# Shared expert woven into the last attention half, tokens scattered straight from their buffer, two experts loaded ahead, in a post-norm decoder layer with a mixture of experts

**Profiler page.** One profiled execution on the slowest core, in us unless ns is written; L12 is line 12 of the kernel. 1 busy time (PEld: TensorE's weight loads), 2 busy tenths in 40 slices (PEclk: granted clock), 3 DMA queues, 4 the chain that ended last, 5 costly groups with the idle time before them and its releaser, 6 DMA issues. The chain is left out here.

```text
span 839.8 us, 15299 instructions
## 1 busy us (share of the span) xinstructions
PE 763.3 (91%) x4874; PEld 579.8 (69%) x4875; DVE 405.6 (48%) x801; ACT 348.2 (41%) x907; POOL 247.5 (29%) x266
## 2 busy tenths in 40 slices
PE   7889999999999999955999989999999999999970
PEld 5767676876877676534999966776766766767750
DVE  3677878889788766125855532122221221222213
ACT  1233655465556635615543303334334334343324
POOL 5780220342052012023377711121221221222223
PEclk9988999999999999976999999999999999999985
DMA  9954140504323340008422175621212212212116
GB/s 299 217 145 79 26 142 6 101 28 115 60 43 102 114 79 5 1 1 313 171 75 75 70 189 181 171 31 31 37 26 37 31 31 37 31 31 37 21 18 206
DMA packets 60486, 71.72 MB, mean 85 GB/s; under 512 B 15264, under 2 KB 49952, under 8 KB 59552
## 3 DMA queue, kind: packets, MB, share of 16 engines
q1 hardware_dynamic: 53296, 61.88, 27.4%
q0 software_dynamic: 7152, 9.34, 6.9%
HBM read 45.57 MB, written 25.11 MB: 84 GB/s over the span
## 5 line engine op out<-in xcount | busy, mean ns | idle before, releaser
L1828 PE MATMUL ps<-we,hT 128*128 x624 | 142.8, 382 | 2.5 <-ACT hT L842 2.5
L1828 PEld LDWEIGHTS ps<-we,hT 128*128 128x128 f32 x624 | 119.7, 192 | 35.5 <-issue 20.9
L1808 PE MATMUL ps<-we,xT 128*128 x312 | 140.6, 593 | 1.9 <-issue 1.9
L1341 DVE COPY hp<-ps 128x512 f32<-128x512 f32 x78 | 50.3, 686 | 157.7 <-PE ps L1808 157.7
L1130 DVE TENSOR_REDUCE mx<-ps 128x4 f32<-128x512 f32 (+1 forms) x128 | 103.6, 819 | 21.1 <-PE ps L1639 19.6
L842 ACT ACTIVATE hT<-ps,b1T 128x128 f32<-128x128 f32 x312 | 84.7, 383 | 35.2 <-PE ps L1819 35.2
L1808 PEld LDWEIGHTS ps<-we,xT 128*128 128x128 f32 x312 | 56.2, 190 | 58.1 <-issue 58.1
L628 ACT ACTIVATE xT<-ps 128x256 f32<-128x256 f32 x39 | 14.8, 383 | 181.2 <-PE ps L1791 181.2
L741 ACT ACTIVATE pT<-ps 128x256 f32<-128x256 f32 x128 | 49.1, 384 | 68.9 <-PE ps L1655 58.8
L1639 PE MATMUL ps<-k_stack,q_stack 96*128 96x256 f32 (+1 forms) x256 | 73.2, 372 | 4.7 <-DVE mx L1130 2.6
L607 POOL CAST yidx<-meta 128x1 int32<-128x1 f32 x39 | 7.2, 184 | 234.4 <-ACT yw L851 234.4
(11 more groups left out here) (244 smaller groups left out, 1169.2 us busy)
## 6 DMA issues: line engine op xcount, KB each, us to landing
we<-in_w SPq DMA_DIRECT2D x16, 1024.0 KB
k_stack<-k_rows SPq DMA_DIRECT2D x24, 256.0 KB, 4.6
slot_rows<-attn SPq DMA_DIRECT2D x1, 4992.0 KB, 25.5
xs<-slot_rows SPq DMA_DIRECT2D x39, 128.0 KB, 2.1
k_rows<-k_s SPq DMA_DIRECT2D x16, 256.0 KB, 2.5
q_stack<-q_rows SPq DMA_DIRECT2D x48, 64.0 KB, 5.7
x_raw<-in_xT SPq DMA_DIRECT2D x4, 512.0 KB, 5.3
X<-in_x SPq DMA_DIRECT2D x4, 512.0 KB, 8.5
```

Source lines behind the costliest of these rows:

```text
L1341: last = nc.vector.tensor_copy(hp[:, c * 512:(c + 1) * 512], ps[:, 2 + c, :])
L1808: m = nc.tensor.matmul(ps[:, 2 + c, :], xT[:, q, k, :], w[:, bass.ds(e, 1), k * HID + c * 512:k * HID + (c + 1) * 512].rearrange("p o n -> ...
L1828: m = nc.tensor.matmul(ps[:, 6, 0:D], hT[:, c, :], w[:, bass.ds(e, 1), KD * HID + c * D:KD * HID + (c + 1) * D].rearrange("p o n -> p (o n)"),
```

**Timings so far.**

| | before |
|---|---|
| median of 3 runs | 845.65 us (845.25 to 845.93) |
| profiled execution, its own time | 841.61 us |
| its span in the profile | 839.8 us |
| mean granted TensorE clock | 0.958 of full |
| PE busy | 763.3 us (91%) |
| DVE / ACT / POOL busy | 405.6 / 348.2 / 247.5 us |

**Computes.**

```python
x = _layernorm(x + attn(x))                 # causal, one head of 256
x = _layernorm(x + xattn(x, ctx, ctx))      # 16 heads, blocks of 128, local softmax + window softmax
# ffn, T = 2048 tokens, DIM 256, HID 1024, E = 8 experts, K = 2
logits = xf @ gate_w + gate_b
top_w, top_i = jax.lax.top_k(logits, K)
gw = jax.nn.softmax(top_w, axis=-1)
combine = (gw[:, :, None] * jax.nn.one_hot(top_i, E)).sum(axis=1)
for e in range(E):
    h = jax.nn.gelu(xf @ w1[e] + b1[e], approximate=False)
    out = out + combine[:, e:e + 1] * (h @ w2[e] + b2[e])
shared = jax.nn.gelu(xf @ ws1 + bs1, approximate=False) @ ws2 + bs2
x = _layernorm(x + out + shared)
```

**Modification.**

- The shared expert's first three chunks are issued among the last attention half and its tail (turn, output projection, norm, gates), where there was `keep_clock` and waiting. All `keep_clock` calls there and before the last chunk go.
- Both halves of the shared weights are split into two parts by VectorE during the last half; before, ScalarE and VectorE, and GpSimd for the second half, did it after the gates.
- The chunks are transposed by PE straight from `X`, and VectorE splits them straight from PSUM; two copies by ScalarE per chunk go.
- The last second norm's scaling is done by VectorE, no longer by GpSimd.
- `X` gets two more columns for the token's index and its gate, and GpSimd scatters from it without a copy: all tokens for their first expert, then, after the first 16 have landed, all for their second. At most two scatters are under way.
- Two experts are loaded ahead instead of four, and earlier; the other six follow in pairs after the last chunk. The rows of `slot_rows` are fetched by ScalarE's queue.
- The last chunk's output matmuls come after the transposes of the first two expert tiles.

```diff
 CHUNKS = T // CT
+Y_BANK = (1, 3, 1, 3, 1, 3, 1, 6)
 PIECES = T // (2 * P)
-EARLY = 4
+EARLY = 2
 
 
 WARM = 24
 WARM_B = 16
-WARM_T = 14
-WARM_E = 20
 ROW = D + 2
 PARTS = ((0, 0), (0, 1), (1, 0))
 PAIRS = HALF // 2
...
-        X = sb("X", [P, B * NT, D])
+        XW = sb("XW", [P, B * NT, ROW])
+        X = XW[:, :, 0:D]
         ident = sb("ident", [P, P])
         zero = sb("zero", [P, 1, 1])
         causal = sb("causal", [P, P])
...
 
         sh = ExitStack()
         sb("early", [P, (1 + EARLY) * EW], F, sh)
-        ws_s = sb("ws_s", [P, 2, EW], FR, sh)
+        xT_s = sb("xT_s", [P, 2, 2, KD, CT], FR, sh)
+        sb("w2_home", [P, 24 * D], F, sh)
+        ws1_s = sb("ws1_s", [P, 2, KD * HID], FR, sh)
+        sb("at_home", [P, 2 * KD * S], F, sh)
+        ws2_s = sb("ws2_s", [P, 2, NH * D], FR, sh)
         h_s = sb("h_s", [P, 2, NH, CT], FR, sh)
-        xT_s = sb("xT_s", [P, 2, KD, CT], FR, sh)
         h_full = sb("h_full", [P, NH, CT], F, sh)
...
             body(B - 1, False, True)
 
 
...
+            sp.wait_ge(s["x_kept"], 2 * B - 1)
+            sp.wait_ge(s["x1_ps"], B)
             sp.dma_start(b1T[:, 0:NH], bs1T_d).then_inc(s["eb_in"], 16)
             sp.dma_start(b1T[:, NH:], b1T_d).then_inc(s["eb_in"], 16)
-            sp.dma_start(b2b[:, 0, :], bs2_d.partition_broadcast(P)).then_inc(s["eb_in"], 16)
-            sp.dma_start(b2b[:, 1:, :], b2_d.partition_broadcast(P)).then_inc(s["eb_in"], 16)
+
             def load_expert(e):
                 sp.dma_start(we[:, e, 0:KD * HID].rearrange("p (k n) -> p k n", k=KD),
                              w1_d[e].rearrange("(k p) n -> p k n", p=P)).then_inc(s["we_in"], 16)
                 sp.dma_start(we[:, e, KD * HID:].rearrange("p (k n) -> p k n", k=NH),
                              w2_d[e].rearrange("(k p) n -> p k n", p=P)).then_inc(s["we_in"], 16)
 
+            sp.wait_ge(s["pv_done"], 8 * 2 * B)
             for e in range(EARLY):
                 load_expert(e)
+            sp.wait_ge(s["eb_in"], 32)
+            sp.wait_ge(s["g_ps"], B)
+            sp.wait_ge(s["x_kept"], 2 * B)
+            sp.wait_ge(s["pad_out"], 48)
+            sp.dma_start(b2b[:, 0, :], bs2_d.partition_broadcast(P)).then_inc(s["eb_in"], 16)
+            sp.dma_start(b2b[:, 1:, :], b2_d.partition_broadcast(P)).then_inc(s["eb_in"], 16)
 
             def rows_kept(c):
                 sp.wait_ge(s["sy_out"], c + 1)
                 sp.dma_start(row_sum[bass.ts(c, CT), :].rearrange("(n p) d -> p n d", p=P),
                              shared_y[:, bass.ds(2 * c, 2), :]).then_inc(s["kept_out"], 16)
 
-            with sp.Fori(0, CHUNKS - 3) as c:
+            for c in range(CHUNKS - 3):
                 rows_kept(c)
             for q in range(2):
                 sp.wait_ge(st_sent[q], 16 * 2 * T // P // 2)
-            sp.wait_ge(s["sxT_ps"], CHUNKS)
             for q in range(2):
                 sp.dma_start(xs[:, q, :], slot_rows[q * P:(q + 1) * P, 0:D]).then_inc(xs_in[q], 16)
             sp.dma_start(meta[:, :, :], slot_rows[:, D:].rearrange("(i p) m -> p i m", p=P)).then_inc(s["meta_in"], 16)
...
                 body(b, False, False)
             body(B - 1, False, True)
             norm_pow(2 * B - 1, 1)
-            norm_x2(B - 1, 2 * B - 1)
+            pool.wait_ge(s["at_ps"], B)
+            pool.wait_ge(s["cb_out"], 2 * B)
...
@@ -564,41 +554,27 @@
             nc.gpsimd.tensor_copy(step128[:, :].rearrange("p (a b) -> p a b", a=2), R["lg2"][:, 0:2, :].bitcast(I32))\
                 .then_inc(s["consts2"], 1)
             nc.gpsimd.tensor_copy(tile_no[:, :], table[:, :]).then_inc(s["consts2"], 1)
-            nc.gpsimd.tensor_copy(meta_tab[:, :, :, 0].rearrange("p t k -> p k t"),
-                                  R["mask"][:, 0:4, :].bitcast(I32).rearrange("p (k a) e -> p k (a e)", k=2))\
+            nc.gpsimd.tensor_copy(XW[:, :, D], R["mask"][:, 0:2, :].bitcast(I32).rearrange("p a e -> p (a e)"))\
...
 
 
-            pool.wait_ge(s["ws_hi"], 2)
...
-                                    ALU.subtract).then_inc(s["ws2_lo"], 1)
             pool.wait_ge(s["consts2"], 12)
             pool.wait_ge(s["pad_out"], 48)
             pool.wait_ge(s["slots_ready"], 1)
-            def scatter(v, q, first):
-
-                t = 2 * v + (q - 2)
-                if not first:
-                    pool.wait_ge(st_sent[q], 32 * (v - 1))
-                nc.gpsimd.tensor_copy(stage[:, q, :, 0:D], X[:, bass.ds(t, 1), :].broadcast_to([P, 2, D]))
-                nc.gpsimd.tensor_copy(stage[:, q, :, D:], meta_tab[:, bass.ds(t, 1), :, :].rearrange("p o k m -> p (o k) m"))
-                nc.gpsimd.tensor_copy(sidx[:, q, :, 0], slot_tab[:, bass.ds(t, 1), :].rearrange("p o k -> p (o k)"))\
-                    .then_inc(st_step[q], 1)
-                pool.wait_ge(s["slots_ready"], 1)
-                pool.wait_ge(st_step[q], v)
-                for k in range(2):
+            for k in range(2):
+                if k:
+                    for q in range(2):
+                        pool.wait_ge(st_sent[q], 8 * T // P)
+                    nc.gpsimd.tensor_copy(XW[:, :, D + 1], r1["g2"][:, :]).then_inc(s["gate_set"], 1)
+                    pool.wait_ge(s["gate_set"], 1)
+                for t in range(T // P):
+                    if t >= 2:
+                        pool.wait_ge(st_sent[t % 2], 8 * k * T // P + 16 * (t // 2))
                     pool.indirect_dma_start(
-                        out=slot_rows, out_offset=bass.IndirectOffsetOnAxis(ap=sidx[:, q, k, :], axis=0),
-                        in_=stage[:, q, k, :], in_offset=None).then_inc(st_sent[q], 16)
-
-            scatter(1, 0, True)
-            scatter(1, 1, True)
-            with pool.Fori(2, T // P // 2 + 1) as v:
-                scatter(v, 0, False)
-                scatter(v, 1, False)
-
-
-            pool.wait_ge(s["meta_in"], 16)
+                        out=slot_rows, out_offset=bass.IndirectOffsetOnAxis(ap=slot_tab[:, t, k:k + 1], axis=0),
+                        in_=XW[:, t, :], in_offset=None).then_inc(st_sent[t % 2], 16)
+
+
             pool.wait_ge(s["kept_out"], 16 * CHUNKS)
 
             def rows_out(t, q):
...
                 body(b, False, False)
             body(B - 1, False, True)
             half(None, 2 * B - 1)
-            glue_and_attention1(B - 1, None, None, False)
+            act.wait_ge(s["cb_out"], 2 * B - 1)
+            local_weight(2 * B - 1, 1)
+
+            def shared_gelu(c, j):
+                act.wait_ge(s["sh_ps"], 4 * c + j + 1)
+                if c:
+                    act.wait_ge(s["sh_split"], 4 * c - 2 + 2 * (j // 2))
+                for i in range(2):
+                    last = nc.scalar.activation(h_full[:, 2 * j + i, :], ps[:, 4 + j, i * CT:(i + 1) * CT], ACT.Gelu,
+                                                bias=b1T[:, 2 * j + i:2 * j + i + 1])
+                last.then_inc(s["sh_out"], 1)
+
+            act.wait_ge(s["eb_in"], 32)
+            for j in range(4):
+                shared_gelu(0, j)
+            for away in q_away:
+                act.wait_ge(away, 16 * B)
...
-                nc.scalar.activation(xs[:, :, :], X[:, bass.ds(2 * c, 2), :], ACT.Copy).then_inc(s["sx_out"], 1)
-
...
-            x_rows(0)
-            act.wait_ge(s["ws_in"], 32)
-            for i in range(2):
-                copy(ws_s[:, 0, i * KD * HID:(i + 1) * KD * HID], ws[:, i * KD * HID:(i + 1) * KD * HID], "ws_hi")
-            x_turned(0, True)
-            x_rows(1)
-            act.wait_ge(s["eb_in"], 64)
-            shared_gelu(0, True)
-            x_turned(1)
-            x_rows(2)
-            act.wait_ge(s["r_exp_in"], 1)
-            nc.scalar.activation(r1["e2"][:, :], r1["e2"][:, :], ACT.Exp).then_inc(s["r_exp"], 1)
-            with act.Fori(1, CHUNKS - 2) as c:
-                shared_gelu(c)
-                x_turned(c + 1)
-                x_rows(c + 2)
-            shared_gelu(CHUNKS - 2)
-            x_turned(CHUNKS - 1)
-            shared_gelu(CHUNKS - 1)
...
-
+            shared_gelu(2, 0)
+            gate_logits(B - 1, 2)
+            for j in range(1, 4):
+                shared_gelu(2, j)
+            for c in range(3, CHUNKS):
+                for j in range(4):
+                    shared_gelu(c, j)
...
                     copy(xT[:, q, :, :], ps[:, 7 * q, 0:KD * P].rearrange("p (k t) -> p k t", k=KD), "xT_out")
+                    if not isinstance(t, int) or t + 2 < TILES:
+                        act.wait_ge(s["table_ready"], 1)
+                        act.dma_start(xs[:, q, :], slot_rows[bass.ts(t + 2, P), 0:D]).then_inc(xs_in[q], 16)
 
                 def gelu(t, q):
                     e = table_expert(t)
...
             body(B - 1, False, True)
-            half(None, 2 * B - 1, 1)
-            glue_and_attention1(B - 1, None, 2 * B - 1)
+
...
+            def x_split(c):
+                dve.wait_ge(s["sxT_ps"], c + 1)
+                if c >= 2:
+                    dve.wait_ge(s["sh_ps"], 4 * (c - 1))
```

(263 more changed lines are left out.)

69 lines of the change are left out of this document (15 added, 54 removed).

**Effect.** Run time went down by 3.0%.

| | before | after |
|---|---|---|
| median | 845.45 us (844.51 to 845.93, 4 runs) | 818.85 us (817.4 to 821.52, 4 runs) |
| ratio | | 0.9697 (0.9682 to 0.9713) |
| profiled execution, its own time | 841.61 us | 818.71 us |
| its span | 839.8 us | 817.0 us |
| PE busy | 763.3 us | 745.0 us |

The account below looks back on a forecast made before the run. TensorE was taken to bound the stretch from the last attention half to the first expert matmul. Gains of 22.2, some 5, 4.7 and about 3 us, 35 at most, less about 10 of new waits, gave 25 us: 821 us, between 810 and 836.

Parts of the forecast that it names:

- the hole of 22.2 us is filled: Tail of the last attention half, 350 to 400 us: three chunks' hidden layers and two outputs fill TensorE's 22.2 us idle.
- The 11 us of work at a lowered clock: TensorE's work between 360 and 380 us, which with the start of the chunks leaves the lowered clock: some 5 us gained.
- about 10 us of new waits in the chain of the tail: Tail: VectorE serves combine, splits, norm and gates in one order, TensorE waits on each step: about 10 us lost.
- a scatter every 1.3 to 1.5 us, done by 455 to 465 us, just as the chunks end: GpSimd's 32 scatters, without copies, take 42 to 48 us from about 411 us, ending as TensorE finishes the chunks.
- the limit of two under way: GpSimd's scatters: if it makes them 2.3 us each, 74 us, the experts start only some 5 us earlier.
- 4.7 us for the idle matmuls: Ahead of the last chunk: the 20 idle matmuls on TensorE go, 4.7 us gained.
- 5 us for the clock: Work between 360 and 380 us and the chunks' start no longer run at a lowered clock: some 5 us gained.
- 3 us from the last output behind the first rows' transposes: Ahead of the first expert matmul: the last output runs there and covers waits, about 3 us gained.
- The strongest way to a slower end: Routing slips 15 us behind VectorE's splits, scatters stay 2.3 us each, TensorE waits at lowered clock: 852 us; slower 0.04.

**Why the prediction was right.**

The forecast was 821 us, between 810 and 836, for the likeliest case; the measured time is 818.85 us. The direction and the main mechanism were right. That the size came out within 2 us is in part luck, as errors cancelled: until only the last output was left, the stretch from the last half on shrank by 34.7 us (131.5 to 96.75 us), where 25 us were forecast for the whole, and 7.7 us were lost again between there and the first expert matmul.

**Main cause.** TensorE had a hole behind the last attention half: a chain of small steps on four engines (combine, turn, projection, norm, gates, weight split), during which it was busy for 27.8 of 50 us and its clock stood at 0.50 for 20 us. Filled with the shared expert's first chunks TensorE is busy for 49.1 of 50 us at clock 1.00. From the end of the last half to the first expert matmul the kernel takes 118.6 us instead of 145.6. But the weave is only half of the cause: the experts can't start before the scatters of the tokens have landed, and with GpSimd's copies between them those took 73 us. With everything but the new scatter, so with the weave and the old staged scatter, the kernel took 835.1 us and that stretch 135.7 us (9.9 us gained); with the scatter from `X` alone the stretch was 144.4 us (1.2 us gained) and the kernel no faster than before (847.32 us, ratio 1.0025); both together gain 27.0 us there. So 16 us of the 27 belong to neither part alone: one takes the work off TensorE's path, the other keeps the scatters from taking its place. What is not shown is how much of the first part needs the weave. In the kernel before 8.0 us of the hole were a wait for GpSimd's scaling of the norm and 8.5 us one for the splits ahead of the first chunk, and the change also moves the scaling to VectorE (1.4 us instead of 3.8) and the weight split ahead; no run has these moves, or the new order of the expert loads, by themselves.

**Step: the hole of 22.2 us is filled.** Right: in the same 50 us, 0.9 us of idle time are left. The 11 us of work at a lowered clock that the forecast put between 360 and 380 us are 9.1 us by the trace of the kernel before; 11.0 us are those up to 390 us.

**Step: about 10 us of new waits in the chain of the tail.** Wrong in place, near in sum. VectorE answered every step in time: from 355.65 to 452.4 us TensorE is busy without a break, 96.75 of 96.75 us. The new wait is at the scatters, 13.2 us before the first expert rows.

**Step: a scatter every 1.3 to 1.5 us, done by 455 to 465 us, just as the chunks end.** This term was mis-sized. They came at 1.73 us each, 53.7 us from the first to the last, and in 10.7 us of that GpSimd waits for one of the two under way to land. They started 4 us earlier than the forecast had it, at 406.9 us, and the last was issued at 460.6 us, inside the forecast window; but the chunks were done at 452.4 us. The forecast named the limit of two under way as the risk and gave 2.3 us each for it, which didn't come about either. How long one takes to land can be read: the last is issued at 460.6 us and the load that waits for it at 463.4 us, 2.8 us later. The Trainium skill ("DMA: Bandwidth & Descriptors", section "Anatomy of one DMA — SWDGE (gpsimd) path") has a fixed cost of about 2.0 us for such a transfer, most of it until the write is confirmed; here 1.9 us lie between the end of the issue, which takes 0.96 us, and that load, which is near it. Two under way with 2.8 us each leave 1.4 us for one at the best (an estimate from these 2.8 us). What makes 1.73 us of it is a pause of 3.6 us between the last scatter of the first experts and the first of the second, and single issues of 1.3 to 2.1 us.

**Step: 4.7 us for the idle matmuls.** Too small. The trace of the kernel before has 26 more of them in the tail (3.47 and 2.98 us), which the sum left out because they count as busy. Together 11.2 us went of the 15.8 us by which TensorE's busy time fell; the remaining 4.6 us are mainly work that no longer runs at the lowered clock (48 matmuls in 5.99 us that took 8.68) and two chunks' transposes that now stand ahead of the stretch, less 2.0 us, as the first rows' transposes and the last output now run at a lowered clock behind the new wait (1.28 and 7.39 us instead of 0.66 and 6.01). The forecast had 5 us for the clock.

**Step: 3 us from the last output behind the first rows' transposes.** Wrong in sign. The waits that it was to cover did go (0.79 and 1.89 us before, 0.34 us after). But as the rows come late, the output, which could fill the wait, stands behind it: from the transposes to the first expert matmul it is now 8.7 us, where it was 2.6. With the output put ahead the stretch is 3.8 us shorter; by the times, 816.35 us and a ratio of 0.9665 (0.9635 to 0.9694), that gain isn't settled.

**Not foreseen: a loss ahead of the tail.** The `keep_clock` calls that were taken out (matmuls whose results nobody reads) also served the glue before the last half, where no shared work was woven in. There TensorE's clock falls to 0.50, its projection takes 4.53 us instead of 3.04, and the stretch up to the end of the last half grows by 2.7 us (0.8 us of it for the transposes of the first two chunks, which stand there now). With those 26 matmuls put back the kernel took 814.89 us (ratio to the kernel before 0.9652 instead of 0.9697), 1.9 us of it visible in that stretch.

**The strongest way to a slower end,** routing that slips by 15 us and scatters at 2.3 us each, did not come: routing was 4 us early. What the old staged scatter costs in the changed kernel was measured: 16 us, and with 835.1 us (ratio 0.9889) even that kernel is 1.1% faster than the one before.

**What to carry to other kernels.**

When work is woven into a latency chain, look for the next thing that the following stage needs: filling TensorE's hole pays only as far as the other producers (here GpSimd's scatters) come forward with it, and two changes that gave 1 and 10 us alone gave 27 together here. Count matmuls that only hold the clock as idle time when you size a hole, and when you remove them, check each place that the same line served. Try the last filler ahead of a wait and not behind it, once the wait is the longer of the two: here that was 3.8 us in the trace.

**What the runs showed of the hardware.**

A denser row of scatters is not better in these two kernels. With at most four under way instead of two, GpSimd issues one every 1.27 us without any wait between (1.43 us on average, with the pause between first and second experts), and TensorE begins to lose time between matmuls, in gaps of up to 1.6 us for which the profile shows no semaphore. In all four rows of scatters (two in each trace) the first gap begins 0.3 to 0.7 us after GpSimd starts to issue the tenth scatter of the row, 12 to 13.5 us into it, and the last ends 1.9 to 3.0 us after it starts the row's last one. The changed kernel then took 826.06 us (ratio to the kernel before 0.9793) against 818.85 us (0.9697): its stretch from the last half to the first expert matmul grew by 8.6 us, with 12.1 us of gaps in place of the 13.2 us wait and 8.6 us more of busy time at a lowered clock. The kernel before with the scatter from `X` took 862.96 us (1.0241) against 847.32 us (1.0025), and the same stretch grew by 20.3 us, 10.6 us of it idle time and 9.7 us busy time. With two under way the traces of these two kernels have no such gap, in rows of 16 scatters as well. The number allowed is not the whole of it: the kernel before too lets four be under way, in pairs between copies at 2.33 us each, and its trace has no such gap.

What holds TensorE up stays open. The Trainium skill ("Runtime: NRT & Kernel Launch", section "Instruction fetch mechanics") says that an engine fetches its instructions through its own DMA queue while it runs, and that a taken branch to a page that isn't held makes it wait for such a fetch. That fetch was the first suspect, since the changed kernel unrolls the chunks; but the looped chunks of the kernel before show the same gaps, from 424 to 457 us, in a stretch where the instruction queues move nothing (their transfers come at 416 and at 500 us). So fetching new instructions for the loop is not the cause. Most matmuls keep their 0.28 us (medians 283 and 284 ns), which speaks against slower reads of their data; those that take up to 0.58 us come with the lowered clock. A limit of three was not tried.
